# Pairwise stage of a four-layer kernel: second layer of two rounds in one stretch, finer signals, deeper rings, later search

### What is the reference?

```python
B, S, D = x.shape                                  # 4, 512, 512
xn = layernorm(x) * gamma + beta
h = jnp.einsum('bsd,fd->bsf', xn, W1)              # 128 features
pair = relu(h[:, :, None, :] - h[:, None, :, :] + b1)
pair = relu(jnp.einsum('bijf,gf->bijg', pair, W2) + b2)   # 128 -> 64
sim = jnp.einsum('bijg,og->bijo', pair, W3)[..., 0] + b3  # 64 -> 1
sim = sim.at[:, diag, diag].set(0.0)
_, top_idx = jax.lax.top_k(sim, 51)                # mask: the 51 best keys of each row
...                                                # sparse attention, feed forward, attention b, feed forward
```

### What does the change do?

Four things change in the pairwise stage. The second layer of two rounds is issued in one stretch after each odd round (the odd round before and the even round just done). `pair_out` counts pairs of rows rather than steps, and TensorE waits for each pair's own bank rather than for both of a step; VectorE and ScalarE wait by pair likewise. The ring `pair_mid` has six steps (before four) and `pair_in` twenty rows (before sixteen). The first search step of a tile comes after round 3 of the next tile (before: after round 1), and similarities are copied after round 1 (before: after round 0).

```diff
--- before.py
+++ after.py
@@ -176,14 +176,14 @@
         27: ("turn3",), 29: ("features",), 30: ("row_sum",), 33: ("largest",), 34: ("turn_largest",),
         38: ("spread_largest",), 42: ("scale",), 43: ("parts",), 44: ("upper_halves",), 46: ("row_bias",),
         48: ("lower_halves",), 49: ("qk",), 52: ("qk_low",), 53: ("values",), 57: ("values_out",)}
-N_PAIR, NG = 16, 4
+N_PAIR, NG = 20, 6
 
 
 def order_of_pairs():
 
 
     order = [("split_w2",)] + [("project", 0, part) for part in FIRST] + [("act_row", 0, 1)]
-    rounds, behind = [], None
+    rounds, behind = [], []
     for tile in range(B * NT):
         b = tile // NT
         for r in range(16):
@@ -191,20 +191,22 @@
             order.append(("pair", tile, r))
             if r % 2 and (tile, r) != (B * NT - 1, 15):
                 order.append(("act_row", tile + (r + 2) // 16, (r + 2) % 16))
-            if behind:
-                order.append(("layer2", *behind))
-                if behind[1] == 15:
-                    order.append(("sim", behind[0]))
-                    rounds += [("top", behind[0], i) for i in range(8)]
-            behind = (tile, r)
-            if r % 2 and rounds:
+            if r % 2:
+                for step in behind:
+                    order.append(("layer2", *step))
+                    if step[1] == 15:
+                        order.append(("sim", step[0]))
+                        rounds += [("top", step[0], i) for i in range(8)]
+                behind = []
+            behind.append((tile, r))
+            if r % 2 and rounds and (r > 1 or rounds[0][1] < tile - 1):
                 order.append(rounds.pop(0))
             if b == 0:
                 order += [("project", 0, part) for part in FIRST_LATER.get(at, ())]
             if b + 1 < B:
                 order += [("project", b + 1, part) for part in NEXT.get(at, ())]
-    order += [("layer2", *behind), ("sim", behind[0])]
-    return order + [("top", B * NT - 1, i) for i in range(8)]
+    order += [("layer2", *step) for step in behind] + [("sim", B * NT - 1)]
+    return order + rounds + [("top", B * NT - 1, i) for i in range(8)]
 
 
 def order_of_attention_a():
@@ -496,14 +498,15 @@
             for g in range(2):
                 n = 32 * tile + 2 * r + g
                 bank = 2 * (n % 2)
-                pe.wait_ge(p.mid_made, 2 * (n - 1))
                 pe.wait_ge(p.pair_in_made, n + 1)
                 for which in range(2):
+                    pe.wait_ge(p.mid_made, 2 * (n - 2) + which + 1)
                     if r % 2 and g and which:
                         pe.wait_ge(p.act_row_made, 8 * tile + r // 2 + 1)
                         for half in range(2):
                             s = nc.tensor.matmul(ps[F2 * half:F2 * half + F2, bank + which, :], p.w2_scaled[:, :],
                                                  p.pair_in[:, (4 * n + 2 + half) % N_PAIR, :], start=True, stop=True)
+                        s.then_inc(p.pair_out, 1)
                         continue
                     for part, (w_part, of_word) in enumerate(((p.w2_hi, 1), (p.w2_lo, 1), (p.w2_hi, 0))):
                         for half in range(2):
@@ -511,7 +514,7 @@
                             s = nc.tensor.matmul(ps[F2 * half:F2 * half + F2, bank + which, :], w_part[:, :],
                                                  words.rearrange("p (s two) -> p s two", two=2)[:, :, of_word],
                                                  start=part == 0, stop=part == 2)
-                s.then_inc(p.pair_out, 1)
+                    s.then_inc(p.pair_out, 1)
         elif kind == "layer2":
             tile, r = at
             w = tile % 2
@@ -618,8 +621,8 @@
             dve.wait_ge(p.words_made, b + 1)
             for g in range(2):
                 n = 32 * tile + 2 * r + g
-                dve.wait_ge(p.pair_out, n + 1 - N_PAIR // 4)
                 for i in range(2 if r % 2 and g else 4):
+                    dve.wait_ge(p.pair_out, 2 * (n - N_PAIR // 4) + i // 2 + 1)
                     row = tile % NT * P + 32 * (2 * g + i // 2) + 2 * r + i % 2
                     s = nc.vector.tensor_scalar(p.pair_in[:, (4 * n + i) % N_PAIR, :],
                                                 p.key_words[:, b % 2, :], p.row_words[:, b % 2, row:row + 1], None,
@@ -700,8 +703,8 @@
                 bank = 2 * (n % 2)
                 act.wait_ge(p.mid_read, n + 1 - NG)
                 act.wait_ge(p.row_bias_made, tile // NT + 1)
-                act.wait_ge(p.pair_out, n + 1)
                 for which in range(2):
+                    act.wait_ge(p.pair_out, 2 * n + which + 1)
                     rows = (tile % NT * P + 32 * (2 * g + which) + 2 * r) // 2
                     bias = p.row_bias[:, tile // NT % 2, rows:rows + 1]
                     if r % 2 and g and which:
@@ -712,7 +715,7 @@
             tile, r = at
             b, n = tile // NT, 32 * tile + 2 * r + 1
             act.wait_ge(p.parts_made, b + 1)
-            act.wait_ge(p.pair_out, n + 1 - N_PAIR // 4)
+            act.wait_ge(p.pair_out, 2 * (n + 1 - N_PAIR // 4))
             for half in range(2):
                 row = tile % NT * P + 32 * 3 + 2 * r + half
                 s = nc.scalar.activation(p.pair_in[:, (4 * n + 2 + half) % N_PAIR, :], p.key_part[:, b % 2, :],
```

### Where does the old version spend its time?

How to read it: one execution, slowest core, us unless ns; L and a number is a source line. 1 busy time by engine, 2 the same in 40 slices (tenths; PEclk the granted TensorE clock), 3 DMA queues, 4 the chain that set the end, 5 groups by cost and what they waited for, 6 DMA issues and landing times.

```text
span 3350.7 us, 46195 instructions
## 1 busy us (share of the span) xinstructions
PE 3151.4 (94%) x18065; PEld 1744.5 (52%) x18065; DVE 2140.2 (64%) x4098; ACT 1528.0 (46%) x2512; POOL 571.9 (17%) x423
## 2 busy tenths in 40 slices
PE   6999999999999899999899999987899987999999
PEld 2333333333333344444378888853444434888887
DVE  5987988888888777677253443444766765443443
ACT  4877777777877456666521111112433442111110
POOL 1000000000000343533011100002444551001100
PEclk9999999999999789999889999998999988999999
DMA  2000000000000000000010100023323312000001
GB/s 70 1 1 11 1 1 11 1 1 11 1 1 1 1 2 1 2 1 1 21 56 20 38 19 1 1 72 105 95 63 95 95 32 76 19 19 19 19 1 50
DMA packets 32253, 87.07 MB, mean 26 GB/s; under 512 B 7139, under 2 KB 7140, under 8 KB 29605
## 3 DMA queue, kind: packets, MB, share of 16 engines
q1 hardware_dynamic: 29702, 83.96, 8.4%
q10 hardware_dynamic: 2336, 0.17, 0.0%
HBM read 59.60 MB, written 20.97 MB: 24 GB/s over the span
## 4 chain that ended last, share of the span: by engine, by line
PE 40%; DVE 3%; DMA 2%; POOL 2%; issue 2%; ACT 1%; SPq 0%; POOLq 0%; DVEq 0%; ACTq 0%
PE ps L1111 21%; PE ps L1125 10%; PE ps L1470 3%; POOL ex_sum L1438 2%; PE ps L1534 2%; DMA k_stack<-halves 1%; PE ps L1501 1%; PE ps L1512 1%; PE ps L1458 1%; PE ps L1486 1%; DMA halves<-lo_b 1%; PE ps L1523 0%; PE ps L1093 0%; DVE out_t L1583 0%; DMA ffn_raw<-in_w_ffn 0%
## 5 line engine op out<-in xcount | busy, mean ns | idle before, releaser
L624 DVE TENSOR_SCALAR pair_in<-key_words,row_words 128x512 f32<-128x512 f32 x1792 | 727.4, 482 | 75.4 <-PE ps L511 72.1
L709 ACT ACTIVATE pair_mid<-ps,row_bias 128x512 f32<-128x512 f32 x896 | 573.0, 686 | 237.0 <-PE ps L511 193.8
L511 PE MATMUL ps<-pair_in,w_hi 128*64 128x512 f16 x3584 | 610.9, 393 | 26.4 <-DVE pair_in L624 25.4
L1189 ACT ACTIVATE ffn_silu<-ps 128x512 f32<-128x512 f32 x128 | 76.3, 596 | 829.9 <-PE ps L1111 829.9
L1152 DVE TENSOR_TENSOR ffn_inner<-ffn_silu,ps 128x512 f32<-128x512 f32 x128 | 88.0, 688 | 566.2 <-PE ps L1111 566.2
L511 PEld LDWEIGHTS ps<-pair_in,w_hi 128*64 128x64 f16 x3584 | 206.1, 108 | 401.8 <-ACT pair_mid L709 189.0
L920 DVE TENSOR_REDUCE maxes<-ps 128x2 f32<-128x1024 f32 x256 | 311.2, 1225 | 113.7 <-PE ps L856 112.6
L964 ACT ACTIVATE ex<-ps 128x512 f32<-128x512 f32 x512 | 300.9, 597 | 130.9 <-PE ps L875 113.2
L511 PE MATMUL ps<-pair_in,w_lo 128*64 128x512 f16 x1792 | 355.6, 390 | 0.0
L1111 PE MATMUL ps<-ffn_z_hi,ffn_w_hi 128*128 128x512 f32 x1024 | 276.5, 392 | 7.6 <-DVE ffn_z_lo L1144 7.6
L1111 PE MATMUL ps<-ffn_z_lo,ffn_w_hi 128*128 128x512 f32 x1024 | 277.0, 393 | 0.0
(11 more groups left out here) (190 smaller groups left out, 4376.7 us busy)
## 6 DMA issues: line engine op xcount, KB each, us to landing
ffn_raw<-in_w_ffn SPq DMA_DIRECT2D x16, 1536.0 KB, 6.5
q_stack<-halves SPq DMA_DIRECT2D x48, 256.0 KB, 5.1
k_stack<-halves SPq DMA_DIRECT2D x48, 256.0 KB, 5.9
halves<-hi_b SPq DMA_DIRECT2D x16, 512.0 KB, 2.6
halves<-lo_b SPq DMA_DIRECT2D x16, 512.0 KB, 3.6
x<-in_x SPq DMA_DIRECT2D x8, 512.0 KB, 5.6
out<-x SPq DMA_DIRECT2D x4, 1024.0 KB, 4.2
wb_qk<-in_wb_qk SPq DMA_DIRECT2D x1, 2048.0 KB, 7.6
```

The source lines that it names most:

```text
L511: s = nc.tensor.matmul(ps[F2 * half:F2 * half + F2, bank + which, :], w_part[:, :], words.rearrange("p (s two) -> p s two", two=2)[:, :, o ...
L624: s = nc.vector.tensor_scalar(p.pair_in[:, (4 * n + i) % N_PAIR, :], p.key_words[:, b % 2, :], p.row_words[:, b % 2, row:row + 1], None, A ...
L709: nc.scalar.activation(p.pair_mid[:, n % NG, which, :], ps[:, bank + which, :], ACT.Relu, bias=bias).then_inc(p.mid_made, 1)
```

### What were the times without the change?

| what | value |
|---|---|
| time, median of 3 runs | 3346.95 us (3339.94 to 3349.87) |
| profiled execution, its time | 3352.04 us |
| profiled execution, its span | 3350.7 us |
| PE busy, 60 to 150 us / 300 to 450 / 600 to 750 / 900 to 1050 | 87.11 of 90 / 146.25 / 143.63 / 147.80 of 150 us |
| DVE busy, same stretches | 75.00 / 136.63 / 131.57 / 132.04 us |
| ACT busy, same stretches | 69.90 / 120.23 / 116.81 / 118.51 us |
| granted TensorE clock, same stretches | 1.00 / 0.99 / 1.00 / 1.00 |
| second layer, line 525 | 2048 matmul records, 8 per round, 256 rounds |

### What did the forecast say?

The prediction took TensorE to bound the pairwise stage. From 3347 us it took 22 us for switches and 18 us for starvation, giving 3307, and allowed 3 us for new small waits: 3310 us, range 3293 to 3330.

### Faster or slower?

Change in run time: -1.7%.

The changed kernel took 3286.71 us (median of 4 runs, 3286.01 to 3291.01) against 3343.44 us for the kernel before (4 runs, 3339.09 to 3349.87): a ratio of 0.9828, 95% interval 0.9814 to 0.9843, 56.7 us less. The forecast had the right side, but its time of 3310 us is 23 us too long and the measured time lies 6 us under its range.

The account below looks back on a forecast made before the run.

Parts of the forecast that it names:

- TensorE bounds the stage: Pairwise stage: TensorE busy 143.6 to 148.7 of every 150 us, so only time taken off TensorE moves the end.
- The starvation: TensorE runs out of rows 12 times, 21.9 us; later search and four more ring rows take 18 us away.
- The switches: TensorE entering and leaving second-layer fp32 blocks: pairing blocks saves 0.17 us a pair (0.08 to 0.27), 22 us (10 to 34).
- The entry of 0.09 us: An f16 step takes 0.32 instead of 0.23 us before a second-layer block; one such loss goes per pair of rounds.
- I take 0.08 us net: Assumed saving per pair from one return to f16 fewer, net of any gap where block follows block; rows don't show either.
- Waits that are already satisfied: Per-pair signals and the ring of six cost TensorE nothing, as satisfied waits inside a round show no gap.
- the finer signals are a safeguard: Per-pair signals and the ring of six keep ScalarE from holding the banks in the longer run of four steps.
- the way to slower: Four first-layer steps, two steps of banks: ScalarE delays TensorE 0.4 us a pair, 51 us, giving 3358 us; slower by over 0.3%: 0.05.
- new small waits: Allowance of 3 us added where the projections crowd VectorE.

### Why was the prediction right in direction and short in size?

The change took 56.7 us off (3286.71 against 3343.44 us), 55.8 us of it in the pairwise stage, which here is the time from the first first-layer matmul to the last of the second layer (1086.1 us before, 1030.3 us after). The cause has two halves, each shown by a run of its own. Moving a tile's first search step one pair of rounds later, alone on the kernel before, gave 29.3 us (3318.45 against 3347.76 us for the kernel before beside it), 28.4 us of it in the stage. The second half is the stretch of two second-layer blocks together with TensorE's wait for one bank instead of two, 26.1 us more in the stage: with the later search and the stretch but whole-step waits the kernel took 3318.75 us, with a stage 1.5 us shorter than the later search alone, and with the one wait changed 3289.82 us, with a stage 24.6 us shorter again. The other parts, a ring of twenty rows and signals per pair to ScalarE and VectorE, leave 1.3 us of the stage: without the four rows the changed kernel took 3287.71 us, and the 3289.82 us were reached without them and without the finer `pair_out`. The ring of six steps that the stretch stands on was not tried at another size.

- **TensorE bounds the stage, and only time off TensorE counts: right.** It was busy in 1063.7 of 1087 us before, and all that moved the end were its waits, its clock and its own steps.
- **The starvation, forecast at 18 of 21.9 us: mechanism right, size too small.** The forecast had read in the view of waits that TensorE runs out of rows 12 times, 21.9 us in all, while VectorE waits for a tile's similarities. The step that failed is to take this idle time for the whole cost, "I take 18 of the 21.9 us away". With the search later, alone, the stage is 28.4 us shorter, 27.9 us of it in the pairs of rounds where the stalls stood. Two things made the difference. Idle time is counted from the modelled end of a matmul, so a stall with 1.08 or 1.09 us of it lengthened its pair of rounds by 1.40 us. And behind two of the stalls, with 2.49 and 2.63 us of idle time, the granted clock fell from 2.4 to 1.2 GHz for some microseconds (0.68 and 0.60 as means over 4 us), which cost about 1.3 us each time beside stalls of like length without such a dip.
- **The switches, forecast at 0.17 us a pair, 22 us: mechanism right, size too small, name wrong.** The entry of 0.09 us was read well. The step that failed is "I take 0.08 us net" for the return to f16 and the place where block meets block: it is 0.16 us. The rows show most of it: two blocks in a row take 1.86 us where two single ones took 1.98 us, and one first f16 step of 0.25 instead of 0.23 us goes away with the second return. With one block per round again, the period rose from 7.57 to 7.83 us, 0.26 us a pair, which is 33 us over 127 pairs; that kernel took 3313.03 us, and its stage was 24.6 us longer. What costs isn't the change between f16 and fp32. From f16 rows to fp32 rows of the same 64 columns a step takes its usual 0.22 to 0.23 us, while entering the 32-column blocks costs about 0.10 us more from either type, and moving the stretch so that fp32 rows stood among f16 rows on both sides left the stage at 1029.4 us against 1030.3 us. The Trainium skill, page "TensorEngine Tiling (Array Packing)", section "Key Properties", says that changing the tiling mode, and not merely the tile, drains TensorE. The traces agree with that rule and put a price on it here: of the 0.26 us that one block moved behind another saves, 0.10 us is the entry and 0.16 us the rest. That the width is the reason is argued, not shown by itself: the blocks also differ from the first layer in their operands and their bank, and no run separates these.
- **Waits that are already satisfied cost TensorE nothing, and the finer signals are a safeguard: half right.** They cost TensorE nothing: its f16 steps stay at 0.22 to 0.23 us. But with the stretch in place the wait per bank is worth 24.6 us of the stage (3318.75 to 3289.82 us in all). Without it, the danger that the forecast named as the way to slower, that four first-layer steps in a row outrun ScalarE with two steps of banks, comes true at 0.24 to 0.26 us a pair, and eats what the stretch saves. The forecast gave this wait no term; it is the condition under which the stretch pays.
- **Sum.** Forecast 22 + 18 - 3 = 37 us, where the 3 us stood for new small waits. Measured in the stage, 28.4 us for the later search and 27.4 us for the rest, which is 0.26 us a pair, 32.6 us, less 5.2 us lost again (the new waits for rows show 4.7 us of idle time). Both gains were taken too small, by about 10 us each, and either error alone would have left the time inside the range; its low end, 3293 us or 54 us below the time it started from, was just too high for both.

### What carries over to other kernels?

Group TensorE work by the width of its column tiles rather than by its type: here each block of another width cost 0.10 us on entry and some more on return, and blocks of the same width ran on at no price. When work that had been a pause between steps is taken out, look at who used the pause: here ScalarE's reading of the banks, and one wait per bank instead of per step decided between 1.5 and 26.1 us. An in-order engine that waits for a result two engines away should have its wait put where the rows already made last longer than the wait. Price such a stall from start to start, with the clock that may fall behind it: 27.9 us here, where the idle time came to 21.9 us.

### What did the runs show of the hardware that was not expected?

- Changes of type on TensorE from f16 to fp32 at the same 64 columns are free (0.22 to 0.23 us, a plain step), and back likewise (a group of fp32 rows takes 0.86 us to the next f16 step, 0.95 us to a 32-column block); changes from 64 to 32 columns are not (0.32 instead of 0.22 us from f16, 0.52 instead of 0.42 us from fp32).
- One stall of TensorE of 2.49 us was followed by a granted clock of 0.68 over the 4 us from 196 us, falling about a microsecond after the restart, although TensorE had been busy for nearly all of the stage before. Two of the 12 stalls had such a dip; four others of 2.49 to 2.69 us had none, and these runs don't show what decides it. The short gaps of 0.24 us in each pair of rounds, where the stretch was run with whole-step waits, had no dip behind them (granted clock 1.00 over that kernel's stage).
- A stall of 0.24 to 0.26 us in each of the 98 pairs without projection work, some 25 us, showed as only 2.0 us of idle matmul time; it is read from start to start. The total wait of the weight loads behind ScalarE is no measure of it: 189.9 us with this stall, 185.8 us in a kernel without it.
